# Gates for a mixture of experts, broadcast by DMA from memory or from the SBUF partition that holds them

## The edit

The tensor in memory, the store to it and the wait for that store are gone. `load_gates` takes its source from `gates_t` in SBUF: one partition, whose row is named 128 times by a step of zero. The destination, the slots, the order of the loads and their waits are the same.

```diff
-        gates_stored = [sem(f"gates_stored{n}") for n in range(HALVES)]
...
-        gates_dram = nc.dram_tensor("gates_scratch", [E, TOK], F32).ap()
...
             def load_gates(row, slot, n):
                 at = slice(n * HALF, (n + 1) * HALF)
-                sp.dma_start(gates_all[:, slot, n, :], gates_dram[row, at].to_broadcast([P, HALF])).then_inc(gate_loaded[n][slot], 16)
+                sp.dma_start(gates_all[:, slot, n, :], gates_t[row, at].unsqueeze(1).to_broadcast([1, P, HALF])).then_inc(gate_loaded[n][slot], 16)
 
             for n in range(HALVES):
                 at = slice(n * HALF, (n + 1) * HALF)
                 sp.wait_ge(gates_t_ready, n + 1)
-                sp.dma_start(gates_dram[:, at], gates_t[:, at]).then_inc(gates_stored[n], 16)
-                sp.wait_ge(gates_stored[n], 16)
                 for e in range(1, AHEAD + 1):
                     load_gates(slice(e - 1, e), e % AHEAD, n)
```

## The program it belongs to

```python
x = x + xattn(layernorm(x), ctx, ctx, Wq, Wk, Wv, Wo, bo, mask)      # causal softmax attention
h = layernorm(x)                                                     # (1024, 128)
logits = h @ gate_w.T                                                # (1024, 16)
_, sel = top_k(logits + expert_bias, 4)
rw = softmax(take_along_axis(logits, sel))
g = zeros(1024, 16).at[arange(1024)[:, None], sel].add(rw)           # the gates
swiglu = lambda x, wg, wd, wu: (silu(x @ wg.T) * (x @ wu.T)) @ wd.T
routed = sum(g[:, e:e+1] * swiglu(h, w1[e], w2[e], w3[e]) for e in range(16))
out = x + swiglu(h, sw1, sw2, sw3) + routed
```

## Baseline

| | before |
|---|---|
| time, median of 3 runs | 231.37 us (231.35 to 232.11) |
| time of the profiled execution | 233.05 us |
| span of the profiled execution | 231.2 us |
| granted TensorE clock, mean | 0.993 |
| busy: TensorE / VectorE / ScalarE / GpSimd | 213.9 / 144.0 / 154.1 / 114.3 us |
| multiplication by the gates, GpSimd, 32 times | 41.0 us, 1298 ns each |
| its share of the chain that ended last | 11% |
| loads of gates | 32 of 256 KB, 3.3 us each from issue to landing (median) |
| all that DMA moved | 15.85 MB, mean 69 GB/s |

### Its profile

How to read it: one execution, slowest core, us unless ns; L and a number is a source line. 1 busy time by engine, 2 the same in 40 slices (tenths; PEclk the granted TensorE clock), 3 DMA queues, 4 the chain that set the end, 5 groups by cost and what they waited for, 6 DMA issues and landing times.

```text
span 231.2 us, 4218 instructions
## 1 busy us (share of the span) xinstructions
PE 213.9 (93%) x1198; PEld 178.1 (77%) x1198; DVE 144.0 (62%) x579; ACT 154.1 (67%) x445; POOL 114.3 (49%) x123
## 2 busy tenths in 40 slices
PE   5689799999999999999999999569999999999993
PEld 5669679999999999999999988447676776677771
DVE  4639967365583655836658798964556555655662
ACT  3247778878978789787897977356475645665562
POOL 6618523234243342433427473224777777688660
PEclk9999999999999999999999999979999999999999
DMA  5970079000000000000000000501953333432002
GB/s 164 207 210 0 4 235 344 4 0 1 0 0 0 0 0 0 0 0 0 0 0 6 1 3 6 181 0 33 288 210 127 121 91 108 127 127 52 0 0 91
DMA packets 11758, 15.85 MB, mean 69 GB/s; under 512 B 1088, under 2 KB 6720, under 8 KB 11744
## 3 DMA queue, kind: packets, MB, share of 16 engines
q1 hardware_dynamic: 11600, 15.55, 22.8%
q10 hardware_dynamic: 144, 0.13, 0.2%
HBM read 15.09 MB, written 0.59 MB: 68 GB/s over the span
## 4 chain that ended last, share of the span: by engine, by line
PE 46%; POOL 15%; DVE 15%; issue 12%; DMA 6%; ACT 4%; SPq 0%; POOLq 0%; DVEq 0%
POOL gated L370 11%; PE bank L931 10%; PE bank L949 8%; PE bank L878 6%; PE bank L880 6%; PE bank L879 6%; PE bank L939 5%; DMA w_raw<-wo 4%; DVE bank L853 3%; POOL wk_hl L375 3%; ACT b_h L523 2%; DVE normed L579 2%; PE bank L885 2%; DVE probs L628 1%; DMA k_sb<-gates_scratch 1%
## 5 line engine op out<-in xcount | busy, mean ns | idle before, releaser
L317 POOL TENSOR_TENSOR probs<-probs,row_inv 128x512 f32<-128x512 f32 x32 | 33.4, 1043 | 62.2 <-DVE row_inv L637 62.2
L416 ACT ACTIVATE probs<-probs,row_min 128x128 f32<-128x128 f32 x128 | 49.5, 394 | 0.0
L370 POOL TENSOR_TENSOR gated<-silu,k_sb 128x512 f32<-128x512 f32 x32 | 41.0, 1298 | 14.9 <-ACT silu L517 12.1
L878 PE MATMUL bank<-normed_h,wq_hl 128*128 128x512 f32 (+2 forms) x100 | 41.3, 413 | 0.6 <-DVE bank L853 0.2
L523 ACT ACTIVATE b_h<-bank 128x512 fp32r<-128x512 f32 x34 | 20.3, 598 | 27.9 <-DVE bank L853 27.9
L857 DVE TENSOR_TENSOR b_l<-bank,b_h 128x512 fp32r<-128x512 f32 x34 | 23.5, 691 | 24.3 <-ACT b_h L523 24.3
L879 PE MATMUL bank<-normed_l,wq_hl 128*128 128x512 f32 (+2 forms) x100 | 36.7, 367 | 0.0
L628 DVE CUSTOM_DVE_ANT_0 probs<-bank,bias 128x128 f32<-128x128 f32 x128 | 29.5, 286 | 9.4 <-issue 6.5
L949 PE MATMUL bank<-u,probs_t 128*128 128x128 f32 x256 | 33.8, 275 | 0.0
L931 PE MATMUL bank<-k_sb,q_sb 128*128 128x256 f32 x128 | 33.2, 382 | 0.3 <-DVE k_sb L611 0.3
L949 PEld LDWEIGHTS bank<-u,probs_t 128*128 128x128 f32 x256 | 32.0, 191 | 0.5
(11 more groups left out here) (124 smaller groups left out, 399.0 us busy)
## 6 DMA issues: line engine op xcount, KB each, us to landing
k_sb<-gates_scratch SPq DMA_DIRECT2D x32, 256.0 KB, 3.3
w_raw<-experts SPq DMA_DIRECT2D x1, 3264.0 KB, 11.9
w_raw<-wq SPq DMA_DIRECT2D x2, 256.0 KB, 5.1
w_raw<-wk SPq DMA_DIRECT2D x2, 256.0 KB, 6.1
w_raw<-wv_t SPq DMA_DIRECT2D x1, 512.0 KB, 6.7
w_raw<-wo SPq DMA_DIRECT2D x2, 256.0 KB, 7.8
out_t<-out_sb SPq DMA_DIRECT2D x2, 256.0 KB, 2.0
x_sb<-x SPq DMA_DIRECT2D x1, 384.0 KB, 8.0
```

The lines of the kernel that those rows point to most:

```text
L317: nc.gpsimd.tensor_tensor(at, at, over(row_inv[:, s % 2], T), ALU.mult).then_inc(probs_ready, 1)
L370: nc.gpsimd.tensor_tensor(gated[:, k % 2, :], silu[:, k % 2, :], gates_all[:, e % AHEAD, n, :], ALU.mult).then_inc(gated_done, 1)
L416: last = nc.scalar.activation(at, at, ACT.Exp, scale=-1.0, bias=row_min[:, s % 2, h:h + 1], accum_out=row_sum[:, s % 2, h:h + 1])
L878: nc.tensor.matmul(out, w_hi, m_hi, start=start, stop=False)
```

## Measured

New time over old: 1.850, so slower.

| | before | after |
|---|---|---|
| time, median of 4 runs | 231.74 us (231.35 to 232.37) | 428.74 us (428.15 to 431.59) |
| ratio after / before | | 1.850 (95% interval 1.843 to 1.858) |
| time of the profiled execution | 233.05 us | 428.15 us |
| span of the profiled execution | 231.2 us | 426.4 us |
| busy: TensorE / VectorE / ScalarE / GpSimd | 213.9 / 144.0 / 154.1 / 114.3 us | 255.3 / 145.1 / 152.7 / 113.5 us |

The kernel takes 197 us longer, and its engines do almost the same work: VectorE, ScalarE and GpSimd are within 1.4 us of before. The page of the kernel after: the granted clock of TensorE, the busy share of DMA and its GB/s in 40 slices of 10.7 us, then the chain that ended last by engine and by line, then one DMA issue with its count, size and median time to landing.

What follows compares the result with a forecast made beforehand. The prediction took the 32 gate loads, each from one SBUF partition, as the bound: 142.1 us until the gates are ready, 32 x 9.7 = 310 us, then 7.2 us, about 460 us in all, range 320 to 510 us.

Steps and rivals of the forecast that it cites:

- The path of the end moves from GpSimd to the loads: At the experts: the 32 gate loads, not GpSimd's multiplication, set the pace, following each other without a gap from 142.1 us.
- The prediction's starting point: At the experts before the change: GpSimd's multiplication by the broadcast gates sets the pace; gate loads only stay ahead of it.
- the sum: Whole kernel: 142.1 us until the gates lie in SBUF, 310 us of loads, 7.2 us behind the last; about 460 us.
- The length of a load, estimated at 9.7 us: Each 256 KB gate load from one SBUF partition: about 9.7 us, the middle of 12.2 and 7.3 us.
- a sixteenth of the busiest slice (12.2 us): Upper bound for one gate load: a sixteenth of 344 GB/s is 21.5 GB/s, so 256 KB takes 12.2 us.
- a sixteenth of what two stores out of SBUF showed (7.3 us): Lower bound for one gate load: 224 KB more in 0.4 us, 36 GB/s for a sixteenth, so 7.3 us.
- One partition as the narrow thing: Source of each gate load: one partition is reached through a sixteenth of the path that serves all 128.
- Thirty-two loads in a row, 310 us: Gate loads from 142.1 us, when the first half's gates lie in SBUF: 32 x 9.7 = 310 us, without a gap.
- The rest of the sum: Around the loads: first half's gates in SBUF at 142.1 us, and 7.2 us behind the last load.
- The other side: Gate loads from one partition as fast as from memory; GpSimd stays the limit, store's 1.6 us goes: 229.8 us; faster 0.10.

## Afterwards

### Why the prediction was right, and what was mis-sized

The main cause: the kernel takes 428.74 us in place of 231.74 because each of the 32 loads of gates now reads its 256 KB out of one SBUF partition at 27 GB/s, 9.6 us a load, where the kernel before issued one every 2.15 us. Loads whose rows lie in the same four neighbouring partitions share one such narrow way out of SBUF, so most of them follow one another. With the source of every load spread over partitions 0 to 3 the kernel took 488.25 us at 25 GB/s; with partitions 0, 4, 8 and 12, and nothing else changed, 241.31 us at 102 GB/s.

- **The path of the end moves from GpSimd to the loads: right.** The prediction said that loads from one partition would follow each other without a gap and set the pace. In the trace after, the loads hold 52% of the chain that ended last, issuing one takes SyncE 9588 ns in place of 320, and GpSimd's work is almost the same (113.5 us, before 114.3). The prediction's starting point, that GpSimd's multiplication paced the experts before, is not shown: between 171 and 213 us the chain ran through GpSimd, but it was busy for 32.62 of 42 us and TensorE for 41.55. No run tested which of them set the pace, and the sum doesn't depend on it.
- **The length of a load, estimated at 9.7 us: right, but so close by luck.** It was the middle between two bounds, a sixteenth of the busiest slice (12.2 us) and a sixteenth of what two stores out of SBUF showed (7.3 us). Measured: 9.59 to 9.64 us, 27 GB/s. Each bound misses by over 2 us; the second rests on 0.4 us between two landings, and the smaller of its stores read 16 partitions and not 128. The runs read partitions 0 to 15 only and found four ways there; how many serve all 128, and so the sixteenth, they don't show. The Trainium skill, "SBUF — State Buffer", section "Door 1: The DMA port swizzle", gives four neighbouring partitions one port of 27.6 GB/s and partitions 0 to 15 four ports with 104. The runs agree: 25 to 27 GB/s and 99 to 102.
- **One partition as the narrow thing: too narrow a view.** The prediction spoke of the path that one partition gets. It is shared by four: reading partitions 0 to 3 together was no faster than reading one (25 against 27 GB/s).
- **Thirty-two loads in a row, 310 us: too long by 30 us.** This is the term that was mis-sized. From gates ready to the last multiplication it took 280.0 us. Where the order of the experts passes from one group of four partitions to the next, loads of both groups run side by side: the slices there show 34, 51, 39, 33, 53 and 35 GB/s in place of 27. The excess, 83 GB/s over slices of 10.7 us, is 0.89 MB or 3.4 loads, about 32 us. That loads of different groups overlap was shown by a kernel whose loads each read one partition, but mostly of another group than the neighbour in the queue: 57 GB/s and 306.61 us.
- **The rest of the sum: nearly right.** The end behind the last multiplication was estimated at 7.2 us and took 7.5. The gates were ready at 138.9 us and not at 142.1; in the traces of the kernel after and of those with other source partitions, which do the same work up to there, that start lay between 138.9 and 141.3 us, so most of the 3.2 us is spread between executions. The sum gives the span; that the time is longer than the span (428.15 against 426.4 us) was left out of it.
- **The other side, loads that keep their pace while only the store's 1.6 us goes: it didn't come.** Even when all sixteen partitions served each load, with the store gone (GpSimd then gets a mix of gates, so this measures only the loads), the kernel took 242.47 us, 4% more than the 232.38 us of the kernel before in the same measurement: 99 GB/s is 2.65 us a load, and the kernel before issued one every 2.15 us. What leaving out the store would save by itself was not measured.

TensorE's clock fell too, and that reads as a consequence. Two stretches, 171 to 213 us of the kernel before and 145 to 209 us of the kernel after: length, busy time of TensorE (matmul and weight load), VectorE, ScalarE and GpSimd with counts, granted clock, busy share of DMA, GB/s.

```profile
171.00:213.00 42.00, 41.55 (x164) 28.75 (x163) 24.13 (x36) 24.53 (x46) 32.62 (x29) 1.00 0.35 109
```

```profile
145.00:209.00 64.00, 27.62 (x73) 18.36 (x71) 11.16 (x21) 12.40 (x21) 8.90 (x8) 0.65 0.90 27
```

TensorE was busy nearly all the time at 1.00, the full 2.4 GHz; starved of work, busy 27.62 of 64 us, it was granted 0.65 on average, a mix of that level and the half. Its matmuls became longer (255.3 us busy in place of 213.9), but it waited for loads anyway. From 159 us on the loads and their issues hold nine tenths of the chain that ended last in the kernel after, so little of that cost can lie on the path; no run took the clock by itself. The end behind the last multiplication grew by 0.3 us.

### What to carry to other kernels

Before the source of a broadcast is moved from memory into SBUF, count from how many partitions the bytes come and not how many they reach. Here one partition, or four neighbours, gave 25 to 27 GB/s, while the trip through memory, whose price was one store of 1.6 us for each half, let the same loads run at 109 GB/s between 171 and 213 us and at up to 288. A DMA share of 0.9 says that engines hold transfers, not that they move bytes (0.90 went with 27 GB/s, 0.27 with 102); read the GB/s beside it, and take the length of one transfer from the beat of a full queue, not from its time to landing. When many loads must come from a few partitions, put the rows into different groups of four partitions (0 to 3, 4 to 7 and so on; the runs show this for 0 to 15) and check that neighbours in the queue read different groups. Even the four groups together, at 99 to 102 GB/s, did not reach the time of the trip through memory.

### What the runs showed of the hardware

- With four source partitions, DMA's busy share was 0.23 and 0.27, near a quarter, where sources of one or sixteen partitions had 0.88 to 0.94. The Trainium skill, "DMA: Bandwidth & Descriptors", section "Why a DMA increments its semaphore by 16 and not by 1", says that the number of engines follows from the outermost sizes of both sides, which would be four here; the shares agree. So do the packets that the queue moved in all, 11152 with four source partitions and 11536 with one or sixteen: 12 fewer for each load, as if every engine that takes part closed its share of a load with one packet of its own.
- Those few engines were enough: with partitions 0, 4, 8 and 12 they moved 102 GB/s, about 25 each if they were four, more than the 99 GB/s with a share of 0.94 from sixteen partitions.
- The narrow way gave 27 GB/s when the loads of the kernel after read one partition each and 25 when four engines read four neighbours; why it differs stays open.
